# Decoder layer on one core: spare TensorE products in the second attention, its heads packed by three, and POOL's weight splitting held for the maxima

### What is the reference?

```python
x = layernorm(x + linear_attention(x))              # phi = elu + 1, out @ Wo.T + bo
x = layernorm(x + cross_attention(q=x, k=ctx, v=ctx))
x = layernorm(x + moe(x))                           # 15 experts, best 3 of 15, GEGLU, plus a shared expert
# cross_attention:
logits = einsum('bhqd,bhkd->bhqk', qh, kh) * scale  # masked: query i sees key j only if i >= j - 154 + 512
attn = softmax(logits * b - NEG * (1 - b)); out = einsum('bhqk,bhkd->bhqd', attn, vh) @ Wo + bo
```

### Which lines change?

Four things are changed together, all around the second attention.

1. **Spare products.** `keep_clock(bank, k)` puts k products of 128x512 bf16 (the identity tile with itself, result never read) into TensorE's list: 33 in all, 2 between the transposes of x and the query projection, 10 from `scores(4)` up to the first `scores_T`, 21 behind it. Each needs a free bank: 1, 4 or 7.
2. **Three heads per 32 output rows.** In `va` the heads of u = 0, 1, 2 have their values at columns 8u to 8u+7 and their ones at column 24+u, so `pv(b, 0..2)` add up into the same 32 rows; u = 3 has its own column group. The result is half as wide and stays in its bank. `spread_sums` (a VectorE stream shuffle, rows 24 to 26 to the rows of their heads) takes the place of `o_copy` and `den_bc`; `den_inverse` and `o_normalise` do one 128x308 tile per batch instead of two; `wo_x` does two products per 128 tokens instead of four, with `wop_sb` loaded by thirteen small DMAs on SyncE, behind the first part of w1.
3. **POOL's splitting paused.** The first eight w1lo wait for the first batch's split maxima, the other nine and all w2lo for the second batch's.
4. **Order.** The key means come before the transposes of x and their copy before the query stacks; the constant row follows `scores(2)`, and its result `cb` is copied by ScalarE instead of being added on VectorE (POOL adds the bias apart, four operations more). `scores_T(0)` waits for half of the query sum. `den_inverse(0)` moves from behind `probabilities(11)` to behind `probabilities(9)`; the copies of w2 and of the layernorm rows come later in ScalarE's list.

```diff
+            def keep_clock(bk, k):
+                for _ in range(k):
+                    mm(bank[bk][:].rearrange("p (a n) -> p a n", a=4), ident16[:], ident16[:].unsqueeze(1).broadcast_to([P, 4, P]),
+                       start=True, stop=True)
...
             def pv(b, u):
...
-                o = bank[4 + u // 2][:, (u % 2) * NS:(u % 2 + 1) * NS]
+                o = bank[4 + b][:, (u // 3) * NS:(u // 3 + 1) * NS]
...
-            def den_bc(b):
...
-                    mm(bank[6 + hf][:, 0:2 * NS], selD[:], oraw[:, b, 2 * hf:2 * hf + 2, :].rearrange("p u n -> p (u n)"),
-                       start=True, stop=True).then_inc(S["db_mm"], 1)
...
             def wo_x(b):
...
-                    for u in range(G):
+                    for u in range(2):
...
             scores(8)
+            pe.wait_ge(S["cb_ready"], 1)
+            keep_clock(7, 5)
             max_transposes(0)
+            keep_clock(7, 3)
             scores_T(0)
+            keep_clock(7, 1)
             scores(10)
+            keep_clock(7, 2)
             scores_T(2)
...
             scores_T(10)
-            den_bc(0)
+            keep_clock(7, 2)
             scores_T(12)
...
+            def spread_sums(b):
+                dve.wait_ge(S["pv_mm"], 4 * b + 4)
+                dve.stream_shuffle(rdx[:, b, :], bank[4 + b][:, 0:2 * NS], SPREAD).then_inc(S["db_ready"], 1)
...
             gates(0)
+            spread_sums(0)
+            gate_weights(0)
             o_normalise(0)
...
+                act.wait_ge(S["db_ready"], b + 1)
+                A(rdx[:, b, :], rdx[:, b, :], ACT.Ln).then_inc(S["rln_ready"], 1)
...
+            pool.wait_ge(S["mlo_ready"], 2)
+            for u in range(8):
                 w1lo_stage(u)
```

More of the change, by code:

```diff
@@ L253, in PE_AFTER @@
                          (15, lambda: comb_transposes(1)), (20, lambda: y_transposes(0)))
+        SPREAD = [3 * DH + min(i // DH, 2) for i in range(32)]
         CHUNKS = [0, 2, 4, 6, 1, 3, 5, 7]
@@ L297, in _ @@
             sp.dma_start(w1_sb[:, 0:WA, :], w1T[:, 0:WA, :]).then_inc(S["ld_w1a"], 16)
+            sp.wait_ge(S["c_wop0"], 1)
+            sp.dma_start(wop_sb[:, 1, :], wop[:, 3, :]).then_inc(S["ld_wop"], 16)
+            for u in range(3):
+                for w in range(G):
+                    r = 32 * w + DH * u
+                    sp.dma_start(wop_sb[r:r + DH, 0, :], wop[32 * w:32 * w + DH, u, :]).then_inc(S["ld_wop"], 16)
             sp.wait_ge(S["num_mm"], 4)
@@ L419, in _ @@
             wo_a(1)
+            def keep_clock(bk, k):
+                for _ in range(k):
+                    mm(bank[bk][:].rearrange("p (a n) -> p a n", a=4), ident16[:], ident16[:].unsqueeze(1).broadcast_to([P, 4, P]),
+                       start=True, stop=True)
+            pe.wait_ge(S["vx_ready"], 2)
+            for b in range(B):
+                o = bank[7][:, b * P:(b + 1) * P]
+                mm(o, vx[:, b, 0, :], mcol[:].broadcast_to([P, P]), start=True, stop=False)
+                i = mm(o, vx[0:C2, b, 1, :], mcol[0:C2, :].broadcast_to([C2, P]), start=False, stop=True)
+            i.then_inc(S["mean_mm"], 1)
+            pe.wait_ge(S["c_ident16"], 1)
             for b in range(B):
@@ L434, in _ @@
                     .then_inc(S["qst_mm"], 1)
[L436 to L442, removed]
             def constant_row():
@@ L619, in _ @@
             scores_T(6)
+            keep_clock(7, 1)
             max_transposes(1)
-            pe.wait_ge(S["m_ready"], 32)
+            keep_clock(7, 1)
             router(0)
+            keep_clock(7, 3)
             scores_T(8)
+            keep_clock(7, 1)
             pv(0, 2)
@@ L635, in _ @@
             pv(1, 3)
-            den_bc(1)
             def fc1(n):
@@ L739, in _ @@
             pool.wait_ge(S["c_va0"], 1)
-            pool.memset(va[:, :, :, :, DH:DH + 1], 1.0).then_inc(S["va_ready"], 1)
+            for u in range(G):
+                s0, s1 = (u, u + 1) if u < 3 else (0, 3)
+                pool.memset(va[:, :, :, G * u:G * u + G, 3 * DH + s0:3 * DH + s1], 1.0).then_inc(S["va_ready"], 1)
             pool.memset(mv_t2[:], 0.0).then_inc(S["c_mvt0"], 1)
@@ L795, in _ @@
             pool.tensor_copy(mv_t2[:, :, 0:QB0], mv_bc[:, :, 0:QB0]).then_inc(S["c_mvt0"], 1)
-            for u in range(U):
+            pool.wait_ge(S["mlo_ready"], 2)
+            for u in range(8):
                 w1lo_stage(u)
-            pool.wait_ge(S["w1lo_ready"], U)
+            pool.wait_ge(S["w1lo_ready"], 8)
             pool.memset(on[:, :, :, 0:QB0], 0.0).then_inc(S["c_on0"], 1)
+            pool.wait_ge(S["mlo_ready"], 4)
+            for u in range(8, U):
+                w1lo_stage(u)
             for u in range(U):
@@ L956, in second_apply @@
                 apply(x2, lambda t: y2[:, t, :], mv2, rstd2, tiles, "x2_ready")
+            def spread_sums(b):
+                dve.wait_ge(S["pv_mm"], 4 * b + 4)
+                dve.stream_shuffle(rdx[:, b, :], bank[4 + b][:, 0:2 * NS], SPREAD).then_inc(S["db_ready"], 1)
             def o_normalise(b):
                 dve.wait_ge(S["c_on0"], 1)
[L961 to L964, removed]
+                dve.wait_ge(S["rdx_ready"], b + 1)
+                dve.tensor_tensor(on[:, b, :, QB0:2 * P], bank[4 + b][:, 0:2 * NS].rearrange("p (u n) -> p u n", u=2),
+                                  rdx[:, b, :].rearrange("p (u n) -> p u n", u=2), mul_).then_inc(S["on_ready"], 1)
             def attended(b, apply_=True):
@@ L1001, in gates, with gate_weights @@
                 dve.tensor_tensor(sel[:, T, :], rep[:, T, 0:E], lg[:, T, 0:E], ALU.not_equal).then_inc(S["sel_ready"], 1)
+            def gate_weights(b):
+                T = slice(b * TPB, (b + 1) * TPB)
                 dve.wait_ge(S["el_ready"], b + 1)
@@ L1043, in _ @@
                 second_apply((2, 3), 2)
+            spread_sums(1)
             o_normalise(1)
@@ L1184, in den_inverse @@
             def den_inverse(b):
[L1186 to L1195 removed]
+                act.wait_ge(S["db_ready"], b + 1)
+                A(rdx[:, b, :], rdx[:, b, :], ACT.Ln).then_inc(S["rln_ready"], 1)
+                act.wait_ge(S["rln_ready"], b + 1)
+                A(rdx[:, b, :], rdx[:, b, :], ACT.Exp, scale=-1.0).then_inc(S["rdx_ready"], 1)
             def w2hi_stage(u0, u1):
```

128 lines of the change are left out of this document (52 added, 76 removed).

### Where does the old version spend its time?

The page is one execution under the profiler, slowest core; times in us unless marked ns, Lnnn a source line. Parts: engine busy times, 40 slices in busy tenths (PEclk is TensorE's granted clock), DMA queues, the critical chain, the costliest instruction groups (busy, mean ns, idle before and its releaser), DMA issues.

```text
span 158.5 us, 2600 instructions
## 1 busy us (share of the span) xinstructions
PE 143.6 (91%) x847; PEld 104.8 (66%) x847; DVE 98.0 (62%) x277; ACT 95.7 (60%) x192; POOL 74.7 (47%) x113
## 2 busy tenths in 40 slices
PE   7899969939999999999979959999999999999950
PEld 2678646726757647859747748887687888888620
DVE  0398898695465520235568676666546966666974
ACT  3385728867632564193987676665466666666761
POOL 8603980099999400000355265555366555556000
PEclk9999999985555555799999999999999999999998
DMA  5849971000000000061016305330465334410013
GB/s 126 226 113 333 415 257 44 2 2 4 0 0 4 0 0 8 4 196 69 26 45 152 114 28 144 113 113 0 143 192 133 108 123 116 129 63 4 2 33 99
DMA packets 9433, 14.59 MB, mean 92 GB/s; under 512 B 1566, under 2 KB 4398, under 8 KB 9164
## 3 DMA queue, kind: packets, MB, share of 16 engines
q1 hardware_dynamic: 9132, 13.90, 28.6%
q10 hardware_dynamic: 288, 0.52, 1.0%
HBM read 13.84 MB, written 0.59 MB: 91 GB/s over the span
## 4 chain that ended last, share of the span: by engine, by line
PE 45%; issue 15%; DVE 14%; POOL 13%; DMA 8%; ACT 3%; POOLq 1%; DVEq 0%; ACTq 0%
POOL ek L809 13%; DMA pT<-comb_d 4%; PE bank L507 3%; PE bank L652 3%; PE bank L535 3%; PE bank L520 3%; PE bank L654 3%; PE bank L653 3%; DMA early<-xT_d 3%; PE bank L341 2%; DVE bank L1056 2%; PE bank L470 2%; PE bank L566 2%; DVE alo L1062 2%; PE bank L485 2%
## 5 line engine op out<-in xcount | busy, mean ns | idle before, releaser
L809 POOL TENSOR_TENSOR ek<-ek,pT 128x512 f32<-128x512 f32 x30 | 38.6, 1289 | 53.9 <-ACT ek L1095 51.6
L1056 DVE SCALAR_TENSOR_TENSOR bank<-bank,b_sb,ek 128x512 f32<-128x512 f32 x34 | 25.8, 758 | 21.1 <-POOL ek L809 19.2
L1095 ACT ACTIVATE ek<-bank,b_sb 128x512 f32<-128x512 f32 x34 | 23.3, 686 | 17.5 <-PE bank L654 17.3
L652 PE MATMUL bank<-x2hi,w1hi 128*128 128x512 f32 x68 | 27.8, 408 | 3.1 <-DVE alo L1062 3.1
L1095 ACT ACTIVATE stacks<-bank,mult_sb 128x512 fp32r<-128x512 f32 x34 | 23.3, 686 | 7.0 <-DVE bank L1056 5.9
L654 PE MATMUL bank<-x2hi,w1lo 128*128 128x512 f32 x68 | 26.8, 394 | 0.0
L653 PE MATMUL bank<-x2lo,w1hi 128*128 128x512 f32 x68 | 26.7, 393 | 0.0
L1062 DVE SCALAR_TENSOR_TENSOR alo<-bank,mult_sb,stacks 128x512 fp32r<-128x512 f32 x34 | 25.3, 743 | 1.0 <-ACT stacks L1095 0.9
L652 PEld LDWEIGHTS bank<-x2hi,w1hi 128*128 128x128 f32 x68 | 12.8, 188 | 8.8 <-DVE alo L1062 4.8
L654 PEld LDWEIGHTS bank<-x2hi,w1lo 128*128 128x128 f32 x68 | 12.8, 188 | 2.9
L653 PEld LDWEIGHTS bank<-x2lo,w1hi 128*128 128x128 f32 x68 | 12.8, 188 | 2.6
(11 more groups left out here) (188 smaller groups left out, 250.6 us busy)
## 6 DMA issues: line engine op xcount, KB each, us to landing
pT<-comb_d SPq DMA_DIRECT2D x30, 256.0 KB, 3.2
early<-w1T_d SPq DMA_DIRECT2D x1, 1536.0 KB, 7.2
late<-w2T_d SPq DMA_DIRECT2D x1, 1088.0 KB, 8.5
early<-w1T_d SPq DMA_DIRECT2D x1, 640.0 KB, 4.3
early<-xT_d ACTq DMA_DIRECT2D x2, 256.0 KB, 4.4
x_sb<-x_d SPq DMA_DIRECT2D x1, 512.0 KB, 9.4
out_d<-y SPq DMA_DIRECT2D x4, 128.0 KB, 1.8
wA_sb<-wA_d SPq DMA_DIRECT2D x1, 256.0 KB, 3.9
```

What stands on the lines that cost most here:

```text
L652: mm(bk[:], w1hi[:, u, c], x2hi[:, s, :], start=True, stop=False)
L809: pool.tensor_tensor(gl[:, n % 2, :], gl[:, n % 2, :], comb_bc[:, s, e % UPL, :], ALU.mult).then_inc(S["gc_ready"], 1)
L1056: dve.scalar_tensor_tensor(out=bank[HBANK[n % 3]][:], in0=bank[HBANK[n % 3]][:], scalar=b1_sb[:, u, 0:1], in1=gl[:, n % 2, :], op0=add_, o ...
L1095: return nc.scalar.activation(out, in_, f, **kw)
```

### What were the times without the change?

| | us |
|---|---|
| runs: median (lowest, highest) | 162.16 (159.02, 162.52) |
| the profiled execution, whole | 160.24 |
| its span, first to last instruction | 158.5 |
| outside the span | 1.74 |
| busy in the span: TensorE, VectorE, ScalarE, POOL | 143.6, 98.0, 95.7, 74.7 |

### Faster or slower?

Run time went down by 4.2%.

| | before | after |
|---|---|---|
| median of four runs, same chip, us (lowest, highest) | 160.59 (159.0, 162.52) | 152.98 (152.79, 153.2) |
| the profiled execution, whole | 160.24 | 153.2 |
| its span | 158.5 | 151.1 |
| busy: TensorE, VectorE, ScalarE, POOL | 143.6, 98.0, 95.7, 74.7 | 139.0, 98.1, 93.2, 76.4 |

The ratio is 0.958, with an interval from 0.9526 to 0.9634: faster by 4.2%. The time lies in the predicted range, but 5.5 us above the forecast of 147.5. It is the time of the rival "midway fall" (152.6).

The account below looks back on a forecast made before the run. TensorE at half its clock was taken to bound the second attention. From 160.24 us, gains of 1.3 before the transposed scores, 10.5 from there to the residual and 0.9 behind it gave 147.5, range 144.5 to 154.

Parts of the forecast that it names:

- midway fall: Rival: clock falls in ScalarE's new wait, low for the second attention's last third; price 5.1 us, 152.6; chance 0.12.
- the ratio of 0.56: Second attention: full-clock over half-clock time of one score block, 0.80 against 1.43 us, applied to TensorE's work there.
- It waits 0.9, with the hand-overs 1.0: TensorE ahead of `scores_T(12)`: wait for ScalarE's probabilities, held by shuffle, Ln and Exp; charged 1.0 us.
- A: Stretch up to the first transposed scores (25.80 to 35.17 us): gain of 1.3 us.
- They hold TensorE for 1.16 us: Key means, moved ahead of the transposes of x: 27.64 to 28.80, partly into waits; scores start 0.45 us later.
- the spares ahead of the transposes: Ahead of the first `scores_T`: 5 + 3 spares, 1.8 us, lie in waits for `maxima_split` and the query sum.
- 21 spares of 0.23: Spares between the first transposed scores and the residual: all charged, 4.83 us added.
- C: Behind the residual: `wo_x(1)` has four products fewer, gain 0.9 us; everything after keeps its length.
- The pause should win nothing for the maxima: POOL's paused splitting: no gain, since one maximum took 0.46 us with POOL idle or at w1lo.
- POOL's cover: POOL ends its low parts by 60.4 us, 3.3 us ahead of its first gate multiplication at 63.7.
- given back later: Rival: experts wait for POOL or gate weights; 2 us allowed, 149.5; chance 0.09 shared with the ScalarE and VectorE rival.
- ScalarE and VectorE become the bound: Rival: at full clock TensorE waits for probabilities and gates more than once; 149.5; chance 0.09 shared with a later give-back.

Follow-up runs that it names:

- e2: The changed kernel without any of its 33 spare products, all else as changed: 156.48 us, ratio 0.9788.
- e1: The changed kernel with eight spare products instead of two behind `scores_T(10)`: 149.96 us, ratio 0.9369.
- e3: The kernel before with 31 spare products at the change's places; heads, order and POOL's list as before: 156.46 us, ratio 0.9767.
- e4: The changed kernel with POOL's eight value copies moved behind its twelve additions: 150.69 us, ratio 0.9401.
- e6: e1 without either wait of POOL for the split maxima: five executions 151.64 to 151.97 us (ratio 0.955), five 159.16 to 163.46.
- e9: e1 without POOL's second wait alone, the one for the second batch's split maxima: 155.74 us, ratio 0.9788.
- e5: e1 and e4 together, with three instead of five spares behind `scores(8)`: 149.92 us, ratio 0.9375.
- e7: e1 with 14 instead of 27 spares behind `scores_T(0)`: 150.12 us, ratio 0.9379.
- e10: e8 with e4's order on POOL and three spares instead of two behind `scores_T(10)`: 149.44 us, ratio 0.9391.
- e8: The changed kernel with `den_inverse(0)` back behind `probabilities(11)`, no spares added: 148.7 to 152.62 us, ratio 0.9336.
- e11: e10 with spares thinned as in e7, 11 behind `scores_T(0)`: median 153.91 us (149.76 to 155.81), no ratio.

### Why was the prediction right and wrong?

- **What bounded the kernel: right.** The second attention at half clock was the loss, and spares hold the clock there (e2 against e1, e3). Blocks went from 1.43 to 0.80 us, so the ratio of 0.56 was right.
- **"It waits 0.9, with the hand-overs 1.0": the sum missed what the wait does.** The wait was there, at the place named, 1.35 us long; the shuffle took 0.49 for the estimated 0.45, Ln and Exp 0.95 for 0.80. The step that failed is that the wait was charged as time alone, while a fall of the clock in this very wait stood among the rivals at 0.12. It cost 3.0 us (e1). That rival had the place right and the price, 5.1, too high: the low clock lasted 6.8 us, until the end of `wo_x(0)`. That its 152.6 came out all the same is due to the other misses below.
- **A, forecast 1.3, measured 0.61.** "They hold TensorE for 1.16 us": the key means took from 20.99 to 22.65, 1.66, since the row at 28.80 in the earlier trace rows was a pair of scores that had slipped in between their last products. And POOL's eight copies, charged at nothing, held VectorE's x for 1.1 us (e4). Scores started 1.12 later instead of 0.45; 0.19 of it was there already at `wo_a(1)` (20.00 against 19.81). That the spares ahead of the transposes were hidden was nearly right: without any (e2) `scores_T(0)` starts at 34.36 instead of 34.56.
- **"21 spares of 0.23": mis-sized.** One between two blocks costs 0.31 (35.36 to 35.67), two 0.53, three 0.75; over eight, five and one such places that is 5.9, not 4.8. A spare costs 0.22, and each interruption of the blocks 0.09 on top.
- **These four make up the miss of the residual**: 3.0 for the clock, 0.7 for A, 0.35 for the wait and 1.05 for the spares are 5.1 of 5.16 us. From there to the profiled time, 0.14 more was lost behind the residual and 0.36 outside the span (2.1 against 1.74).
- **C: right.** From the residual to `fc1(1)` took 5.26 us before (68.00 to the row below) and 4.48 now (61.36 to 65.84), 0.78 gained for the 0.9 forecast.

```profile
73.26 0.48 PE L652 MATMUL bank<-x2hi,w1hi 128*128 128x512 f32 x1
```

- **"The pause should win nothing for the maxima": wrong.** True of the maxima, but the same pause frees the split's four small steps, which the prediction did not look at. Without either pause the first split costs 1.7 us, and half of the executions lost far more (e6); without the second alone, the clock fell (e9). The pause has a price as well: it puts w1lo beside the gates, where `sel` took 0.74, for 0.22 with POOL idle (e6).
- **POOL's cover: right.** It ended w2lo at 56.8, and its first gate multiplication stood at 68.98, waiting for ScalarE and not for its own work. Nothing was given back later.
- **"ScalarE and VectorE become the bound", 149.5: not the first cause, but the floor.** The medians of e1, e5, e7 and e10 all lie between 149.4 and 150.1 whatever is saved on TensorE, since it then waits for the gates and the shuffle (e7) or for `xb` (e5, e10). The expected 149.4 of e5 and 147 of e7 missed for that reason. No execution came under 148.70 (e8): 147.5 was not reached without the fall either.

That the clock fell behind that wait is not settled by its length: it held behind 1.37 us in e4, 1.35 in e7 and 1.70 in e6, and fell behind 0.83 in e9 and 0.33 in e11, and e4, e6 and e8 lose it in some executions only. What in the rows decides it stays open.

### What carries over to other kernels?

A wait of about a microsecond on TensorE, in a stage of narrow products, may cost more than its length: allow for what the stage behind it costs at half clock, and fill it with spare products or move what it waits for. Tiny VectorE steps on the path beside a long run of POOL subtractions cost one POOL instruction each, so look at every step of the chain, not at its longest. Once another engine is next in line, as in e7 against e1, saving spares gains nothing more, and with too few of them the clock can be lost again (e11).

### What was not expected of the hardware?

- The clock fell in e3 at 30.0 us with TensorE busy for two whole microseconds before, with products of the key means and narrow ones. Its last wait of over 0.3 us had ended at 23.64. So a gap directly ahead is not needed for a fall.
- The same list of instructions lost the clock in some executions and kept it in others (e8: 148.7 to 152.62, with mean clocks of 0.991 and 0.974; e6: 151.64 to 163.46, with 0.993 and 0.91).
- Four VectorE steps of 128x16 and 26x16 elements, 0.15 to 0.18 us each, took 0.73 to 0.77 each beside POOL (e6).
